# Cross-attention on one Trainium2 core: outputs of pair t-1 ahead of scores of pair t, cosine products from PSUM by halves, shifts as a full-height product

**Profile.** One profiled execution on the slowest core, in us unless ns is written; L12 is line 12 of the kernel. 1 busy time (PEld: TensorE's weight loads), 2 busy tenths in 40 slices (PEclk: granted clock), 3 DMA queues, 4 the chain that ended last, 5 costly groups with the idle time before them and its releaser, 6 DMA issues. The chain is left out here.

```text
span 2711.9 us, 39325 instructions
## 1 busy us (share of the span) xinstructions
PE 2385.5 (88%) x13204; PEld 1445.9 (53%) x13204; DVE 1664.7 (61%) x1892; ACT 1221.1 (45%) x1263; POOL 1659.8 (61%) x708
## 2 busy tenths in 40 slices
PE   2379999999999999999999999949758999859899
PEld 2134444444444444444444444419646666558788
DVE  4355666666666675676676676618628777868322
ACT  2124444444444444444444444434425566534554
POOL 1027887887887888788787788844214565434111
PEclk9969999999999999999999999979759899879899
DMA  3311111111211211211211111125233555553000
GB/s 118 147 39 51 63 44 63 66 43 58 70 43 54 74 43 51 73 48 51 65 56 51 60 61 51 51 88 209 97 135 115 160 180 166 150 192 113 16 23 23
DMA packets 138455, 221.15 MB, mean 82 GB/s; under 512 B 45068, under 2 KB 100252, under 8 KB 134312
## 3 DMA queue, kind: packets, MB, share of 16 engines
q1 hardware_dynamic: 138408, 220.55, 24.7%
HBM read 119.88 MB, written 49.25 MB: 62 GB/s over the span
## 5 line engine op out<-in xcount | busy, mean ns | idle before, releaser
L806 POOL TENSOR_TENSOR sums<-sums,probs 128x1024 f32<-128x1024 f32 x384 | 996.3, 2595 | 264.0 <-ACT probs L640 245.6
L716 DVE TENSOR_REDUCE maxima<-tops 128x2 f32<-128x1024 f32 x512 | 625.8, 1222 | 294.9 <-PE tops L578 294.9
L640 ACT ACTIVATE probs<-scores 128x2048 f32<-128x2048 f32 x256 | 481.1, 1879 | 410.6 <-PE scores L598 344.8
L610 PE MATMUL o_ps<-probs,v_tokens 128*64 128x512 f32 x2048 | 492.5, 602 | 0.0
L578 PE MATMUL tops<-k_hi,q_hi 64*128 64x512 f32 x1024 | 259.3, 503 | 57.6 <-DVE maxima L716 56.4
L610 PEld LDWEIGHTS o_ps<-probs,v_tokens 128*64 128x64 f32 x2048 | 129.9, 136 | 225.3 <-issue 206.6
L578 PEld LDWEIGHTS tops<-k_hi,q_hi 64*128 64x128 f32 x1024 | 96.7, 185 | 228.7 <-issue 125.3
L801 POOL TENSOR_TENSOR sums<-probs 128x1024 f32<-128x1024 f32 x64 | 183.4, 2865 | 45.0 <-ACT probs L640 45.0
L540 PE MATMUL work<-xt_hi,w_hi 128*128 (+1 forms) x384 | 177.7, 463 | 36.2 <-DMA w_lo<-w_split 26.2
L593 PE MATMUL scores<-q_hi,k_hi 64*128 64x512 f32 x1024 | 202.4, 391 | 0.5 <-ACT probs L640 0.2
L593 PE MATMUL scores<-q_hi,k_lo 64*128 64x512 f32 x1024 | 202.7, 392 | 0.0
(11 more groups left out here) (198 smaller groups left out, 4860.1 us busy)
## 6 DMA issues: line engine op xcount, KB each, us to landing
q_rotated<-q_rows SPq DMA_DIRECT2D x64, 256.0 KB, 2.4
k_rotated<-k_rows SPq DMA_DIRECT2D x64, 256.0 KB, 3.8
divisor<-inv_d SPq DMA_DIRECT2D x64, 256.0 KB, 3.8
o_self<-o_raw SPq DMA_DIRECT2D x32, 512.0 KB, 4.2
po_o_raw<-o_self SPq DMA_DIRECT2D x16, 1024.0 KB, 4.8
ca_q_swapped<-ca_q_rows SPq DMA_DIRECT2D x64, 256.0 KB, 2.3
o_cross<-ca_o_sb SPq DMA_DIRECT2D x32, 512.0 KB, 3.1
pc_o_raw<-o_cross SPq DMA_DIRECT2D x16, 1024.0 KB, 4.8
```

The source lines that it names most:

```text
L610: mm = nc.tensor.matmul(o_ps[head[h]], v[u][:, 2 * kp + j, head[h]], probs[s % 2][:, j, h], start=(s % 4 == 0 and j == 0), stop=(s % 4 == ...
L640: nc.scalar.activation(probs[s % 2][:], scores[:], ACT.Exp, scale=SCALE).then_inc(s_exp.sem, 1)
L716: nc.vector.tensor_reduce(maxima[:, qt // 4, j, :, qt % 4:qt % 4 + 1], tops[:], AX.X, ALU.max) \
L806: nc.gpsimd.tensor_tensor(sums[hf][:], sums[hf][:], probs[s % 2][:, j], ALU.add) \
```

**Starting point.**

| what | value |
|---|---|
| time, median of 3 | 2707.97 us |
| profiled execution: its own time / span | 2713.68 us / 2711.9 us |
| mean granted TensorE clock | 0.947 |
| busy over the span: PE, PEld, DVE, ACT, POOL | 88%, 53%, 61%, 45%, 61% |
| cross-attention: first to last start of a score product | 2042.1 to 2366.6 us |
| 2084 to 2324 us, in six stretches of 40 us: TensorE busy | 36.55, 37.94, 38.34, 38.12, 38.09, 33.87 us |
| the same stretches: granted clock | 0.87, 0.91, 0.91, 0.91, 0.96, 1.00 |

**Task.**

```python
q = _rope(_heads(xq @ wq), sin, cos)            # [4, 16, 1024, 64]
k = _rope(_heads(k_of(ctx)), sin_k, cos_k)      # [4, 16,   64, 64]
sim = einsum('bhnd,bhmd->bhnm', q, k) * 64 ** -0.5
a = softmax(sim, axis=-1)
o = einsum('bhnm,bhmd->bhnd', a, v)             # then o @ wo + bo + x
```

**Change tried.** On TensorE the sums and outputs of pair t-1 are put between the projection of pair t+2 and the scores of pair t; before they stood at the step's end. The products for the maxima write the bank of the sums (`sum_ps`); before they wrote the projection's bank (`work`). VectorE multiplies by the cosines straight from the projection's bank, in two halves around the shift, into a tile of its own (`z_cos`); `z` is a single buffer that only feeds the swapping DMA. The turned maxima fill rows 0 to 7 and 32 to 39 of a 128-row tile, so that the shift is 64 x 512 on VectorE (before: 16 x 1024) and the shift product has 128 rows (before: 16). ScalarE reads the sums before it rounds q and reads the outputs before it takes the exponentials; before, both stood after the exponentials. VectorE starts a step with `p_lo`, and the reciprocal stands ahead of `q_lo`. The order of SyncE and of GpSimd stays.

```diff
-        z = two("q_rows", [P, N], F32)
+        z = sb("q_rows", [P, N], F32)
+        z_cos = two("q_cos", [P, N], F32)
...
-        row_max = sb("row_max", [P, 2, KT], F32)
-        neg_max = sb("neg_max", [2 * KT, KT, P], F32R)
+        row_max = sb("row_max", [P, 4, 32], F32)
+        neg_mask = sb("neg_mask", [DH, KT // 2, P], F32)
+        neg_max = sb("neg_max", [P, HALF], F32R)
+        heads = sb("heads", [P, 2, P], F32R)
... SyncE
                         wait(s_evac, t + 2, 2)
-                        wait(s_rope, t, 2)
+                        wait(s_rope, t, 1)
                         for q in range(2):
-                            sp.dma_start(z_swap[u][q:P:2], z[u][1 - q:P:2]).then_inc(s_swap[u], 16)
+                            sp.dma_start(z_swap[u][q:P:2], z[1 - q:P:2]).then_inc(s_swap[u], 16)
... TensorE: maxima
-                    done(pe, s_evac, t + 1, 2)
+                    done(pe, s_sum_read, t - 2, 1)
                     for qt in range(KT):
-                        mm = nc.tensor.matmul(work[:, qt * P:(qt + 1) * P], q_hi[u][:, qt * P:(qt + 1) * P], kv[b][:, 0],
+                        mm = nc.tensor.matmul(sum_ps[:, qt * P:(qt + 1) * P], q_hi[u][:, qt * P:(qt + 1) * P], kv[b][:, 0],
... TensorE: turn, score, outputs
-                    nc.tensor.transpose(scores[0:2 * KT, 0:P], row_max[:].rearrange("p h q -> p (h q)"),
+                    nc.tensor.transpose(scores[:, 0:P], row_max[:].rearrange("p i a -> p (i a)"),
...
-                                 (k_lo, q_hi[u][:, halves[i]]), (heads[:], shifts)]
+                                 (k_lo, q_hi[u][:, halves[i]]), (heads[:, i], neg_max[:])]
...
-                    done(pe, s_sum_read, t - 1, 1)
+                    done(pe, s_mred, t + 1, 2)
... TensorE: step
-                        done(pe, s_evac, t + 1, 2)
-                        done(pe, s_mred, t, 1)
+                        done(pe, s_cos, t + 1, 1)
                         queries(t + 2, 0)
                     if real(t):
                         turn(t)
                     if real(t + 2):
+                        done(pe, s_cos, t + 1, 2)
                         queries(t + 2, 1)
+                    if real(t - 1):
+                        outputs(t - 1, 1 - u, (b - 1) % B)
                     if real(t):
                         score(t, u, b)
                     if real(t + 1):
                         maxima(t + 1, 1 - u, (b + 1) % B)
-                    if real(t - 1):
-                        outputs(t - 1, 1 - u, (b - 1) % B)
... ScalarE: step
-                            if i == 0:
-                                done(act, s_lo, t, 1)
-                            nc.scalar.activation(z[u][:, halves[i]], work[:, halves[i]], ACT.Copy).then_inc(s_evac.sem, 1)
+                            if i == 0 and real(t + 1):
+                                act.wait_ge(s_swap[1 - u], ((t + 1) // 2 + 1) * 32)
+                            nc.scalar.activation(z[:, halves[i]], work[:, halves[i]], ACT.Copy).then_inc(s_evac.sem, 1)
...
+                    if real(t - 1):
+                        after(act, s_sum, t - 1, 1)
+                        done(act, s_norm, t - 3, 1)
+                        nc.scalar.activation(divisor[1 - u][:], sum_ps[:], ACT.Copy).then_inc(s_sum_read.sem, 1)
                     if real(t + 1):
-                        nc.scalar.activation(q_hi[1 - u][:], z[1 - u][:], ACT.Copy).then_inc(s_hi.sem, 1)
+                        nc.scalar.activation(q_hi[1 - u][:], z_cos[1 - u][:], ACT.Copy).then_inc(s_hi.sem, 1)
+                    if real(t - 1):
+                        after(act, s_pv, t - 1, 1)
+                        nc.scalar.activation(o_raw[1 - u][:], o_ps[:], ACT.Copy).then_inc(s_oraw.sem, 1)
                     if real(t):
                         (the two exponentials)
-                    if real(t - 1):
-                        (the reads of the sums and of the outputs)
... VectorE: step, as it is after the change
+                def cosine(t, u, i):
+                    after(dve, s_evac, t, i + 1)
+                    if i == 0:
+                        done(dve, s_lo, t - 2, 1)
+                    nc.vector.tensor_tensor(z_cos[u][:, halves[i]], work[:, halves[i]], cos[:, halves[i]], ALU.mult) \
+                      .then_inc(s_cos.sem, 1)
...
                     (p_lo of t-1, after its exponentials)
+                    if real(t + 2):
+                        cosine(t + 2, u, 0)
+                    if real(t):
+                        turned = scores[0:DH, 0:P].unsqueeze(1).to_broadcast([DH, KT // 2, P])
+                        nc.vector.tensor_tensor(neg_max[0:DH].rearrange("r (a q) -> r a q", q=P), turned, neg_mask[:],
+                                                ALU.mult).then_inc(s_shift.sem, 1)
+                    if real(t + 2):
+                        cosine(t + 2, u, 1)
                     (z_cos + z_swap of t+1; w_lo; reciprocal of t-2; q_lo of t+1; the two maxima of t+1)
-                    (the product of z and cos over 1024 columns, after the evacuation and the swap)
```

More of the change, by code:

```diff
@@ L168, in phase_setup @@
         s_in, s_mm, s_g, s_f, s_h = (sem(f"setup_{n}") for n in ("in", "mm", "g", "f", "h"))
-        loads = [(keep.ident[:], io["ident"]), (keep.neg_block[:], io["neg_block"].rearrange("p (a q) -> p a q", q=P)),
+        loads = [(keep.ident[:], io["ident"]),
                  (cond[:], io["cond"].rearrange("p (k b) -> p k b", b=B)),
@@ L1240, in phase_cross_attention @@
         kv = [sb(f"kv{b}", [P, 4, P], F32R) for b in range(B)]
-        row_max = sb("row_max", [P, 2, KT], F32)
-        neg_max = sb("neg_max", [2 * KT, KT, P], F32R)
-        heads_raw = sb("heads_raw", [2 * KT, P], F32)
-        heads = sb("heads", [2 * KT, P], F32R)
-        ones_raw = sb("ones_raw", [P, P], F32)
+        row_max = sb("row_max", [P, 4, 32], F32)
+        neg_mask = sb("neg_mask", [DH, KT // 2, P], F32)
+        neg_max = sb("neg_max", [P, HALF], F32R)
+        heads = sb("heads", [P, 2, P], F32R)
         ones = sb("ones", [P, P], F32R)
         probs = sb("probs", [P, N], F32)
+        heads_raw = probs[:, 0:2 * P].rearrange("p (i m) -> p i m", m=P)
+        ones_raw = probs[:, 2 * P:3 * P]
         p_hi = two("p_hi", [P, N], F32R)
@@ L1267, in phase_cross_attention @@
         s_sin = Counter(sem("ca_sin"), 1)
-        s_rope = Counter(sem("ca_rope"), 2)
+        s_cos = Counter(sem("ca_cos"), 2)
+        s_rope = Counter(sem("ca_rope"), 1)
         s_hi, s_lo = (Counter(sem(f"ca_{n}"), 1) for n in ("hi", "lo"))
@@ L1317, in wait @@
                         after_sp(sp, counter, t, n, keep.s_carrier)
-                for dst, src in ((cos[:], io["cos"]), (sin[:], io["sin"]), (heads_raw[:], io["heads"]),
-                                 (ones_raw[:], io["ones_block"])):
+                for dst, src in ((cos[:], io["cos"]), (sin[:], io["sin"]), (heads_raw, io["heads"].rearrange("p (i m) -> p i m", m=P)),
+                                 (neg_mask[:], io["cross_mask"].rearrange("p (a q) -> p a q", q=P)),
+                                 (ones_raw, io["ones_block"])):
                     sp.dma_start(dst, src).then_inc(s_in, 16)
@@ L1381, in _ @@
                     nc.gpsimd.memset(as_f32(tile[:]), 0.0).then_inc(s_zero, 1)
-                pool.wait_ge(s_in, 64)
+                pool.wait_ge(s_in, 80)
                 def step(t, b):
@@ L1399, in _ @@
             def _(pe):
-                pe.wait_ge(s_const, 2)
+                pe.wait_ge(s_const, 4)
                 def queries(t, i):
@@ L1433, in score @@
                     for i in range(2):
-                        shifts = neg_max[:].rearrange("r a q -> r (a q)")[:, halves[i]]
                         parts = [(k_hi, q_hi[u][:, halves[i]]), (k_hi, q_lo[u][:, halves[i]]),
-                                 (k_lo, q_hi[u][:, halves[i]]), (heads[:], shifts)]
+                                 (k_lo, q_hi[u][:, halves[i]]), (heads[:, i], neg_max[:])]
                         for n, (w, x) in enumerate(parts):
@@ L1481, in _ @@
             def _(act):
-                act.wait_ge(s_in, 64)
-                nc.scalar.activation(ones[:], ones_raw[:], ACT.Copy).then_inc(s_const, 1)
-                nc.scalar.activation(heads[:], heads_raw[:], ACT.Copy).then_inc(s_const, 1)
+                act.wait_ge(s_in, 80)
+                nc.scalar.activation(ones[:], ones_raw, ACT.Copy).then_inc(s_const, 1)
+                nc.scalar.activation(heads[:], heads_raw, ACT.Copy).then_inc(s_const, 1)
                 def split_w(hp):
@@ L1495, in step @@
                             after(act, s_proj, t + 2, i + 1)
-                            if i == 0:
-                                done(act, s_lo, t, 1)
-                            nc.scalar.activation(z[u][:, halves[i]], work[:, halves[i]], ACT.Copy).then_inc(s_evac.sem, 1)
+                            if i == 0 and real(t + 1):
+                                act.wait_ge(s_swap[1 - u], ((t + 1) // 2 + 1) * 32)
```

(59 more changed lines are left out.)

**Outcome.** New time over old: 1.0071, so slower.

The changed kernel takes 2729.38 us (median of 5 runs, 2726.18 to 2730.87) against 2709.53 us for the kernel before in the same session. The ratio is 1.0071, with a 95% interval of 1.0059 to 1.0084: it is slower by 0.7%, about 20 us. The profiled execution has a span of 2727.9 us, against 2711.9 us before; the mean granted clock is 0.948 against 0.947.

A forecast was written before the change was run, and what follows sets the result against it. It took a ring of SyncE, DMA and GpSimd, 10.20 us a pair, as the bound; three quarters of 0.42 us, 0.3 us over 32 pairs, is 10 us: 2708 - 10 = 2698 us, range 2665 to 2728 us.

The forecast's parts named there:

- A ring of store, context load, divisor's spread and multiply: Cross-attention, SyncE, DMA and GpSimd: store, context load, spread and next multiply close on themselves, 9.78 us, mean period 10.20 us.
- The change leaves SyncE's order alone, so the ring stays the bound: Cross-attention: the order of store, context load, spread and multiply is unchanged, so it still bounds the pace.
- TensorE's wait for the shift vanishes: TensorE, cross-attention: 17.0 us over 23 pairs, 0.74 us a pair, should go; upper price some 24 us over 32 pairs.
- About 0.3 us a pair is kept, 10 us: Cross-attention: three quarters of the 0.42 us between 10.20 and 9.78 us is kept over 32 pairs.
- A little less waiting where multiply and VectorE meet: GpSimd's multiply against VectorE, cross-attention: slightly less waiting, multiplies being 2.41 to 3.27 us each; no separate gain given.
- The way to the other side: ScalarE's wait ahead of rounding q delays VectorE's reciprocal; if 0.5 us a pair, 2724 us; chance of slower 0.22.
- a gain from the full-height product: TensorE's shift product, cross-attention: said to add more to the upper price of some 24 us, without a figure.

**Why the prediction was wrong.**

The forecast was 2698 us, 10 us faster, with a range of 2665 to 2728 us; the changed kernel took 2729.4 us, about 20 us slower than the kernel before.

The main cause is the place of one wait. ScalarE's read of the sums must wait until GpSimd has multiplied the pair two steps back. In the kernel before it stood behind the exponentials, and there it cost nothing: with it moved away the kernel before took 2709.4 us against 2709.7. The change put it ahead of the rounding of q. Now each end of a multiply starts the rounding of q, the maxima, their turn, the projection, the cosines, the add and, last on VectorE, the reciprocal, whose DMAs lead to the multiply two pairs on: 22.9 us around in one round followed through the trace, and 11.3 us a pair in the middle of the cross-attention, against 10.2 before. With this wait moved behind the rounding of q and the rest of the change kept, the kernel took 2691.6 us (its granted clock was higher too, 1.00 against 0.92 in the middle of the stage; what that gave was not separated).

Point by point:

- *A ring of store, context load, divisor's spread and multiply bounds the kernel before, at 9.78 to 10.20 us a pair.* Not shown. The ring closes in the trace, but with the context load issued behind the divisor's spread the kernel before took 2707.6 against 2709.1 us, and TensorE then stood 7.5 us for that load. The 9.78 us, taken for the ring's own pace, is one of 16 periods, which ran from 9.59 to 11.17 us.
- *The change leaves SyncE's order alone, so the ring stays the bound.* This is the step that failed. An issue order says nothing of when each issue can go. The reciprocal's DMA stands ahead of the store in it, and the reciprocal was now late: in one round of the changed kernel the store went out 2.33 us after the multiply's end, where the kernel before had 0.31 us. What bound in the ring's place is the loop over two pairs, 11.3 us a pair. With the reciprocal put ahead of the add alone, the changed kernel took 2706.8 us instead of 2729.4.
- *TensorE's wait for the shift vanishes.* Right: TensorE waited 17.0 us over 23 pairs before, and there is no such row after. TensorE is busy 24.5 us less over the span. None of it was kept, since waits for the rounding of q and for the maxima took its place.
- *About 0.3 us a pair is kept, 10 us.* Not in the changed kernel. With the wait moved, the kernel was 17.6 us faster than the kernel before, 0.55 us a pair; so the rest of the change is worth that much, the higher clock included.
- *A little less waiting where multiply and VectorE meet.* It moved instead. GpSimd's product by the sines got shorter (mean 3.21 to 2.45 us), and VectorE's remainder of q longer (1.41 to 2.27 us), as did the add (1.21 to 1.92 us), which meets the multiply; both stand in the loop. In one round of the loop the sine product ran from 2216.72 to 2219.10 us, and the remainder, started at 2217.01, ended at 2220.18, 1.08 us after it; undisturbed it takes 1.23 us. With the sine product cut to 64 of 1024 columns the kernel took 2716.5 us. The Trainium skill, page "SBUF — State Buffer", section "Who interferes with whom", says that a VectorE instruction with two inputs in SBUF contends with a GpSimd instruction that reads SBUF, and that the order of issue decides which of the two blocks. The trace agrees in this round: the remainder started 0.29 us after the sine product and took 3.17 us.
- *The way to the other side: the wait ahead of the rounding of q delays the reciprocal and with it the ring; at 0.5 us a pair, 2724 us.* This is what happened. The mechanism was named with its price and taken for the less likely case, and the loop behind it was not summed. Over the 31 intervals between the stage's 32 multiplies it cost 18.5 us, 0.60 us each. That the 2729.4 us lie close to this rival's 2724 us is in part luck, as its 0.5 us was assumed and not worked out.

**What to carry to other kernels.**

Before an operation is moved ahead on an engine, list what then stands behind its waits, and follow the released chain around to the thing that the wait is for: if it closes over n steps, its length divided by n is a bound on the step, to be summed like any other. A wait's total says little of its cost; 28 us of waiting were free in one place, and moving a wait for the same multiply won 37.8 us in another. And a ring that closes in the trace is not yet the bound: taking 1.4 us of DMA issue out of one won nothing here.

**What the runs showed of the hardware.**

Where VectorE and GpSimd meet, the loser changed and the sum moved little. In the kernel before the product by the sines took 3.21 us on the mean and the remainder of q 1.41 us; in the changed one 2.45 and 2.27 us. Before, the sine product started just behind VectorE's product by the cosines, which the change takes from the projection's bank instead, and lost:

```profile
2211.80 1.23 DVE L1573 TENSOR_TENSOR ca_q_rows<-ca_q_rows,ca_cos 128x1024 f32<-128x1024 f32 x1 [0.61 <-DMA ca_q_swapped<-ca_q_rows]
...
2211.85 3.43 POOL L1388 TENSOR_TENSOR ca_q_swapped<-ca_q_swapped,ca_sin 128x1024 f32<-128x1024 f32 x1 [0.99 <-DMA ca_q_swapped<-ca_q_rows]
```

In the changed kernel the sine product mostly starts ahead of the remainder of q, which then loses: in the round at 2217 us and in the next one it ended 1.08 us after the sine product, after 3.17 and 3.45 us. Which of the two loses went by the order in which they started, so a change of order elsewhere can put the loss onto the path.

The full-height shift product showed in TensorE's records. With 16 rows it took 490 ns in the middle and an idle gap of 0.36 us stood ahead of its weight load, with another of 0.24 us ahead of the load behind it:

```profile
2205.99 0.18 PEld L1438 LDWEIGHTS ca_scores<-ca_neg_max,ca_heads 16*128 16x128 f32 x1 [0.36 <-issue]
2205.99 0.49 PE L1438 MATMUL ca_scores<-ca_neg_max,ca_heads 16*128 16x512 f32 x1
```

With 128 rows it takes 389 ns, as the other score products do, and no such gap is left. Over 2084 to 2324 us these gaps came to 22.6 us, about 1 us a pair; the forecast had named a gain from the full-height product and given it no price.
